# An interaction network's layer-1 sums moved to ScalarE, and its top network cut into 64-output matmuls

### What is the reference?

```python
e = jnp.stack([tbl_f[ids[:, f]] for f in range(32)], axis=1)      # (1024, 32, 16) rows of 32 tables
xk, outs = e, []
for W in (W0, W1, W2):                                            # (32, 32, 64), (32, 64, 64), (32, 64, 64)
    xk = relu(einsum('bmd,bhd,mhk->bkd', e, xk, W))               # (1024, 64, 16)
    outs.append(sum(xk, axis=2))                                  # (1024, 64)
z = concatenate(outs, axis=1)                                     # (1024, 192)
h = concatenate([z, dense_ctx], axis=1)                           # (1024, 208)
h = maximum(h @ W_top1 + b_top1, 0)                               # (1024, 512)
h = maximum(h @ W_top2 + b_top2, 0)                               # (1024, 256)
y = h @ W_top3                                                    # (1024, 1)
```

### Which lines change?

Layer 1's sums leave VectorE. ScalarE takes them from `relu` with 32 accumulating copies a step (16 in the small steps), after the top network's pieces of that step and ahead of layer 2's ReLU. Where ScalarE runs several instructions in a row, only the last signals. Each matmul of the top network's first two layers becomes two, of 64 outputs each, written to partitions 0 to 63 and 64 to 127. In its last layer 64 rows of `h2` are now the stationary operand and the weights one moving column, so the output lies over partitions and is stored with one or two DMAs a chunk, 4 bytes a partition.

```diff
             def sums(s, l):
...
                 sums(s, 0)
                 layer(s, 2, x2_ps)
-                sums(s, 1)
...
                     for b in range(ROWS_OF[s] // 2):
                         cols, at = slice(DIM * b, DIM * (b + 1)), FIRST_ROW[s] // 2 + b
-                        act.activation(relu[:, l, cols], ps[:, cols], ACT.Relu,
-                                       accum_out=z[:, l, at:at + 1]).then_inc(relu_done[l], 1)
+                        made = act.activation(relu[:, l, cols], ps[:, cols], ACT.Relu, accum_out=z[:, l, at:at + 1])
+                    made.then_inc(relu_done[l], 1)
                     return
-                if s > 0 and l < 2:
+                if s > 0 and l == 0:
                     act.wait_ge(summed[l], s)
+                if s > 0 and l == 1:
+                    act.wait_ge(act_summed1, s)
...
+            def sums1(s):
+
+                act.wait_ge(relu_done[1], s + 1)
+                for b in range(ROWS_OF[s] // 2):
+                    cols, at = slice(DIM * b, DIM * (b + 1)), FIRST_ROW[s] // 2 + b
+                    made = act.activation(spare[:, cols], relu[:, 1, cols], ACT.Copy, accum_out=z[:, 1, at:at + 1])
+                made.then_inc(act_summed1, 1)
...
                 for c, piece in PIECES.get(s, []):
                     take(c, piece)
+                sums1(s)
                 if s == LAST:
                     mlp_input(FINAL, range(2))
                 finish(s, 2)
...
+            def by_halves(ps, w, moving, first, final):
+
+                for h in range(2):
+                    made = pe.matmul(ps[MAPS * h:MAPS * (h + 1)], w[:, MAPS * h:MAPS * (h + 1)], moving, start=first,
+                                     stop=final)
+                return made
+
+            def third(c, ps):
+
+                for b in range(0, CHUNK_ROWS[c], MAPS):
+                    half_of = slice(b % P, b % P + MAPS)
+                    for k in range(H2_TILES):
+                        made = pe.matmul(ps[half_of, b // P:b // P + 1], h2[:, k, b:b + MAPS], wt3_sb[:, k:k + 1],
+                                         start=k == 0, stop=k == H2_TILES - 1)
+                return made
...
                     for k in range(H1_TILES):
-                        made = pe.matmul(x0g_ps[:, j, 0:n], wt2_sb[:, k, P * j:P * (j + 1)],
-                                         h1[:, k, 0:n], start=k == 0, stop=k == H1_TILES - 1)
+                        made = by_halves(x0g_ps[:, j, 0:n], wt2_sb[:, k, P * j:P * (j + 1)], h1[:, k, 0:n], k == 0,
+                                         k == H1_TILES - 1)
```

More of the change, by code:

```diff
@@ L134, with columns_out, outputs_before @@
 SIGNALS_OF_CHUNK = 5
-PIECES_OF_CHUNK = H1_TILES + H2_TILES + 1
+PIECES_OF_CHUNK = H1_TILES + H2_TILES
 def taken_before(s):
-    return sum(2 if piece in (FIRST_A, FIRST_B) else 1 for i in range(s) for _, piece in PIECES.get(i, []))
-def summed2_after(s):
-    return FIRST_ROW[min(s + 1, LAST)] // 2 + (1 if s == LAST else 0)
+    return sum(2 if piece in (FIRST_A, FIRST_B) else 1 for i in range(s) for _, piece in PIECES.get(i, [])
+               if piece != THIRD)
 def copies_after(s, l):
-    return 4 * sum(1 for i in range(s + 1) if pool_tiles(i, l + 1))
+    return sum(1 for i in range(s + 1) if pool_tiles(i, l + 1))
+def columns_out(c):
+    return -(-CHUNK_ROWS[c] // P)
+def outputs_before(s):
+    return sum(columns_out(c) for i in range(s) for c, piece in PIECES.get(i, []) if piece == THIRD)
 def first_column(s, j):
@@ L216, in cin_tower_kernel @@
         relu = sb("relu", [P, 3, HALF])
+        spare = sb("spare", [P, HALF])
         z = sb("z", [P, 3, BATCH // 2])
@@ L224, in cin_tower_kernel @@
         h2 = sb("h2", [P, H2_TILES, CHUNK_B])
-        y_sb = sb("y_sb", [1, CHUNK_B])
+        y_sb = sb("y_sb", [P, CHUNK_B // P])
         wt3_sb = sb("wt3_sb", [P, HID2 // P])
@@ L260, in cin_tower_kernel @@
         summed = [sem(f"summed{l}") for l in range(3)]
+        act_summed1 = sem("act_summed1")
         zt_ready = sem("zt_ready")
@@ L264, in cin_tower_kernel @@
         mlp_act = sem("mlp_act")
+        y_ready = sem("y_ready")
         stored = sem("stored")
@@ L328, in _ @@
                     sp.dma_start(dst, src).then_inc(mlp_in, 16)
-            sp.wait_ge(stored, 16 * len(CHUNKS))
+            sp.wait_ge(stored, 16 * sum(map(columns_out, range(len(CHUNKS)))))
         @block.gpsimd
@@ L403, in layer @@
                         for h in range(2):
-                            dve.wait_ge(spread_done[l - 1], 4 * s + 2 * h + 2)
+                            dve.wait_ge(spread_done[l - 1], 2 * s + h + 1)
                             product(s, n, group, x, h)
@@ L409, in sums @@
             def sums(s, l):
[L410 to L413, removed]
+                dve.wait_ge(relu_done[l], s + 1)
                 dve.tensor_reduce(z[:, l, FIRST_ROW[s] // 2:FIRST_ROW[s + 1] // 2],
@@ L451, in place_x0g @@
                     act.wait_ge(mlp_act, taken)
+                if outputs_before(s - 1) > 0:
+                    act.wait_ge(y_ready, outputs_before(s - 1))
                 act.activation(x0g_ps[:, :, 0:half(s)], x0g[:, 0:width(s)].rearrange("p (h c) -> p h c", h=2),
@@ L467, in finish @@
                         for copy in range(2):
-                            act.activation(x[MAPS * copy:MAPS * (copy + 1), h, 0:half(s)],
-                                           ps[MAPS * h:MAPS * (h + 1), 0:half(s)], ACT.Relu
-                                           ).then_inc(spread_done[l], 1)
+                            made = act.activation(x[MAPS * copy:MAPS * (copy + 1), h, 0:half(s)],
+                                                  ps[MAPS * h:MAPS * (h + 1), 0:half(s)], ACT.Relu)
+                        made.then_inc(spread_done[l], 1)
                 if l == 2 and s < LAST:
@@ L484, in finish @@
                         for copy in range(2):
-                            act.activation(x_sb[MAPS * copy:MAPS * (copy + 1), half(s) * h:half(s) * (h + 1)],
-                                           relu[MAPS * h:MAPS * (h + 1), l, 0:half(s)], ACT.Copy
-                                           ).then_inc(copied[l], 1)
+                            made = act.activation(x_sb[MAPS * copy:MAPS * (copy + 1), half(s) * h:half(s) * (h + 1)],
+                                                  relu[MAPS * h:MAPS * (h + 1), l, 0:half(s)], ACT.Copy)
+                    made.then_inc(copied[l], 1)
+            def sums1(s):
[4 more added lines that the diff above has]
+                made.then_inc(act_summed1, 1)
             def mlp_input(c, layers):
@@ L493, in mlp_input @@
                     if l == 2:
-                        act.wait_ge(relu_done[2], summed2_after(CHUNKS[c][1] - 1))
+                        act.wait_ge(relu_done[2], CHUNKS[c][1])
+                    elif l == 1:
+                        act.wait_ge(act_summed1, CHUNKS[c][1])
                     else:
@@ L518, in output @@
                 if c > 0:
[L520 to L523, removed]
+                    act.wait_ge(stored, 16 * sum(map(columns_out, range(c))))
+                for col in range(columns_out(c)):
+                    rows = min(P, n - P * col)
+                    act.activation(y_sb[0:rows, col:col + 1], ps[0:rows, col:col + 1], ACT.Copy).then_inc(y_ready, 1)
+                act.wait_ge(y_ready, sum(map(columns_out, range(c + 1))))
+                for col in range(columns_out(c)):
+                    rows = min(P, n - P * col)
+                    act.dma_start(out[first + P * col:first + P * col + rows, :], y_sb[0:rows, col:col + 1]
+                                  ).then_inc(stored, 16)
             def take(c, piece):
@@ L533, in take @@
                 else:
-                    output(c, piece + 1, x0g_ps[0:1, 1, 0:n])
+                    output(c, piece + 1, x0g_ps[:, 1, :])
             def last_chunk():
@@ L541, in last_chunk @@
                     hidden2(FINAL, j, H1_TILES + j + 1, final_ps[j][:, 0:n])
-                output(FINAL, H1_TILES + H2_TILES + 1, final_ps[2][0:1, 0:n])
+                output(FINAL, H1_TILES + H2_TILES + 1, final_ps[2])
             place_x0g(0)
@@ L576, in wait_bank @@
                     s, l = STAGES[n - 2]
-                    pe.wait_ge(relu_done[l], summed2_after(s) if l == 2 else s + 1)
+                    pe.wait_ge(relu_done[l], s + 1)
             def keep_going(x, count):
@@ L623, in mlp @@
                         if c > 0:
-                            pe.wait_ge(mlp_act, PIECES_OF_CHUNK * c)
+                            pe.wait_ge(y_ready, sum(map(columns_out, range(c))))
                     for j in range(2):
[L626 to L629, removed]
+                        ps, at = x0g_ps[:, piece, CHUNK_B * j:CHUNK_B * j + n], P * (2 * piece + j)
+                        by_halves(ps, wt1a_sb[:, at:at + P], zt_a[:, 0:n], True, False)
+                        made = by_halves(ps, wt1b_sb[:, at:at + P], zt_b[:, first:first + n], False, True)
```

(21 more changed lines are left out.)

### Where does the old version spend its time?

How to read it: one execution, slowest core, us unless ns; L and a number is a source line. 1 busy time by engine, 2 the same in 40 slices (tenths; PEclk the granted TensorE clock), 3 DMA queues, 4 the chain that set the end, 5 groups by cost and what they waited for, 6 DMA issues and landing times.

```text
span 607.7 us, 8066 instructions
## 1 busy us (share of the span) xinstructions
PE 571.6 (94%) x2710; PEld 205.2 (34%) x2710; DVE 554.5 (91%) x345; ACT 306.3 (50%) x1355; POOL 471.5 (78%) x357
## 2 busy tenths in 40 slices
PE   0789989999999999999999999999999999999997
PEld 0244322323323333333333333333333333343344
DVE  0289999999999999999999999999999999999490
ACT  0133437454547647454545747454555746453542
POOL 6777576979888888979888898888889888819260
PEclk9999999999999999999999999999999999999998
DMA  3696976868688785767778685858788685755000
GB/s 101 241 345 249 392 278 236 297 238 298 270 294 315 258 330 193 262 234 268 288 294 314 234 298 215 317 198 277 294 290 319 215 307 227 293 225 227 1 2 0
DMA packets 34788, 150.89 MB, mean 248 GB/s; under 512 B 7830, under 2 KB 15578, under 8 KB 18362
## 3 DMA queue, kind: packets, MB, share of 16 engines
q1 hardware_dynamic: 26544, 148.26, 63.7%
q0 software_dynamic: 8192, 2.11, 3.4%
q10 hardware_dynamic: 10, 0.00, 0.0%
HBM read 147.20 MB, written 3.15 MB: 247 GB/s over the span
## 4 chain that ended last, share of the span: by engine, by line
PE 52%; DVE 31%; issue 10%; DMA 3%; POOL 2%; ACT 1%; SPq 0%; DVEq 0%
PE y_ps L568 48%; DVE prod L386 30%; POOL emb L342 2%; PE x0g_ps L634 2%; DVE z L414 2%; DMA x0bc<-x_rows 1%; DMA emb<-table,row_sb 1%; PE x0g_ps L628 1%; PE x0g_ps L639 1%; PE x0g_ps L629 1%; PE x0g_ps L657 1%; DMA off_sb<-id_offset 0%; DMA x_rows<-emb 0%; ACT x_ps L468 0%; ACT h L509 0%
## 5 line engine op out<-in xcount | busy, mean ns | idle before, releaser
L386 DVE TENSOR_TENSOR prod<-x0bc,x_ps 128x2048 f32<-128x2048 f32 (+2 forms) x272 | 465.3, 1779 | 12.6 <-ACT x_ps L468 11.5
L568 PE MATMUL y_ps<-prod,w_sb 128*64 128x512 f32 (+1 forms) x1796 | 389.3, 566 | 11.6 <-DVE prod L386 10.4
L342 POOL DMA_INDIRECT emb<-table,row_sb x256 | 244.7, 956 | 66.9 <-issue 64.2
L356 POOL TENSOR_TENSOR pool_prod<-x0bc,x_sb 128x1024 f32<-128x1024 f32 x95 | 225.8, 2383 | 49.7 <-ACT x_sb L485 36.7
L568 PEld LDWEIGHTS y_ps<-prod,w_sb 128*64 128x64 f32 x1796 | 123.7, 137 | 254.2 <-issue 203.3
L475 ACT ACTIVATE relu<-y_ps 128x16 f32<-128x16 f32 x480 | 79.6, 292 | 115.6 <-PE y_ps L568 115.6
L468 ACT ACTIVATE x_ps<-y_ps 64x512 f32<-64x512 f32 (+1 forms) x136 | 74.1, 545 | 116.4 <-PE y_ps L568 113.6
L568 PE MATMUL y_ps<-pool_prod,w_sb 128*64 128x512 f32 x380 | 97.7, 594 | 0.1
L386 DVE TENSOR_TENSOR prod<-x0bc,x0g_ps 128x2048 f32<-128x2048 f32 (+1 forms) x34 | 71.8, 2152 | 17.0 <-DMA x0bc<-x_rows 15.3
L475 ACT ACTIVATION_READ_ACCUMULATOR relu<-y_ps 128x1 f32 x480 | 79.8, 318 | 0.0
L485 ACT ACTIVATE x_sb<-relu 64x512 f32<-64x512 f32 x120 | 75.4, 628 | 3.2
(11 more groups left out here) (36 smaller groups left out, 81.4 us busy)
## 6 DMA issues: line engine op xcount, KB each, us to landing
x0bc<-x_rows SPq DMA_DIRECT2D x128, 1024.0 KB, 8.0
x0g<-x_rows SPq DMA_DIRECT2D x15, 512.0 KB, 3.8
emb<-table,row_sb POOLq DMA_INDIRECT x256
x_rows<-emb SPq DMA_DIRECT2D x15, 128.0 KB
x_rows<-emb SPq DMA_DIRECT2D x17, 64.0 KB
w_sb<-w SPq DMA_DIRECT2D x2, 512.0 KB, 4.5
x0g<-x_rows SPq DMA_DIRECT2D x2, 256.0 KB, 4.4
wt_sb<-wt SPq DMA_DIRECT2D x1, 512.0 KB, 4.7
```

Source lines behind the costliest of these rows:

```text
L342: pool.indirect_dma_start(emb[:, turn, DIM * n:DIM * (n + 1)], None, table, bass.IndirectOffsetOnAxis(row_sb[:, at:at + 1], 0)).then_inc(g ...
L356: pool.tensor_tensor(pool_prod[:, n % POOL_RING, 0:width(s)], x0bc[:, tile_columns(s, j)], x[:, 0:width(s)], ALU.mult).then_inc(pool_produ ...
L386: made = dve.tensor_tensor(out, left, right, ALU.mult)
L568: made = pe.matmul(ps[MAPS * h:MAPS * (h + 1), 0:half(s)], w, moving[:, half(s) * h:half(s) * (h + 1)], start=first, stop=final)
```

### How long did it take before?

| | |
|---|---|
| time of the profiled execution, its span | 609.47 us, 607.7 us |
| TensorE busy | 571.6 us, 94% |
| VectorE busy | 554.5 us, 91% |
| ScalarE busy | 306.3 us, 50% |
| GpSimd busy | 471.5 us, 78% |
| VectorE's sums (L414), 128x512 | 31 times, 675 ns each |
| ScalarE's summing run of layer 2 (32 pairs of instructions, L475) in the step at 250 us | 250.66 to 255.7 us |
| ScalarE's wait for TensorE before that run | 8.03 us in that step, 115.6 us over 16 runs |
| GpSimd's wait for ScalarE's copy before its first product of layer 2, at 270.57 us | 0.62 us |
| the chain that ended last | PE 52%, DVE 31%, issue 10% |

### What did the forecast say?

VectorE and TensorE together were taken to bound the steps, TensorE alone the last two. The sum was 610.1 - 8.3 (steps) - 3 (TensorE) + 1.3 (ScalarE) + 0.7 (GpSimd), about 600.8 us, range 597 to 605 us.

### Faster or slower?

The kernel needs nearly the same time, 0.43% more.

The changed kernel took 611.75 us, the median of 26 runs (609.07 to 614.4); the kernel before, run beside it, 608.93 us. The ratio is 1.0043, with a 95% interval from 1.003 to 1.0056: slower by about 2.6 us, where 9 us less had been forecast. The profiled execution took 610.65 us, with a span of 608.9 us (before: 609.47 and 607.7).

The account below looks back on a forecast made before the run.

Parts of the forecast that it names:

- The last store costs nothing: End of the kernel: the prediction's sum had no term for the output's last store.
- VectorE's pace set the steps and a sum cost 0.59 us: Steps: VectorE runs without a gap at 34.34 us a step; without the 0.59 us sum it needs 33.75 us.
- 13 sums of 0.59 us and two of 0.33 would shorten the steps by 8.3 us: Steps: 13 of 64 rows at 0.59 us and two small ones at 0.33 us get shorter, 8.3 us in all.
- TensorE was the second bound of the steps: Steps: TensorE needs 34.3 us with a 2.45 us top-network piece; pieces of 1.7 us make it 33.5 us.
- At the end TensorE would give 3 us: Last two steps: TensorE alone bounds; four or five of eight pieces lie on the path, 0.7 us each, some 3 us.
- ScalarE's run would make the end 1.3 us later: End: output, ScalarE's 5.1 us run and last chunk's inputs need 6.6 us where 5.3 us are free, 1.3 us later.
- GpSimd would hold back 0.7 us: Shorter step uses up GpSimd's spare 0.6 us; it may hold back a microsecond or two; 0.7 us in the sum.
- The forecast's other side: 64-output matmuls stay at 0.215 us a record, piece 3.4 us, TensorE sole bound from step 5, about 620 us; slower: chance 0.07.

### Why was the prediction wrong?

It forecast 600.8 us, and the changed kernel took 611.75. The main cause is the last store, which had no term in the sum: cut into 64 pieces of 4 bytes it ends 6.6 us after its issue, instead of 1.5 us, with nothing left to hide it. With the last output put back alone as one row of 256 bytes, the kernel took 604.38 us, 0.994 of the kernel before instead of 1.0043. With the 64 pieces as the only change to the kernel before, that one was slower by 0.88% (5.4 us). That is about half of what the forecast missed; the other terms are below.

- **The last store costs nothing (no term in the sum): wrong, 5.1 us.** The forecast followed the new layout up to the matmul and not to the store.
- **VectorE's pace set the steps and a sum cost 0.59 us: right.** The step went from 34.34 to 33.75 us as forecast.
- **13 sums of 0.59 us and two of 0.33 would shorten the steps by 8.3 us: only half of that was left.** In the profile VectorE's products of the last layer 0 began only 4.15 us earlier (530.83 instead of 534.98). Near 327 and 465 us it stood for 1.9 and 2.4 us, which the forecast had no term for. Output stores of 256 pieces were under way beside the write of the next rows, and the load behind that write waited 11.4 us instead of 6.7; ScalarE placed the next input late, after its sums. With outputs stored as rows 0.7 us at each place were left, both times for ScalarE. What these waits cost on average is not settled: with the four earlier stores put back as well as the last one, the kernel was not clearly faster (0.9933 and 0.994), and in the profile with the last one alone put back only the first of them occurred.
- **TensorE was the second bound of the steps, so that the cheaper pieces were needed for the gain: right in price, of little weight.** A piece went from 2.45 to 1.73 us, and the pauses between 64 and 128 outputs were gone. The Trainium skill, "TensorEngine Tiling (Array Packing)", section "Key Properties", says that changing the tiling mode drains the engine; the trace agrees, with an idle time of 0.81 us ahead of the piece's loads before and 0.29 us after, the same as between other pairs of loads. But with 128 outputs a matmul and the sums moved, the steps took only 2 us more in all, though TensorE was never idle in 240 us of them. That the ring of four product groups lets TensorE fall behind without holding VectorE is the likely reason; no run changed the ring.
- **At the end TensorE would give 3 us: right in size, which is partly luck, since the place was another.** The forecast laid it on the pieces of the last two steps. About 1 us came up to the start of the last layer 2, 0.8 in that layer and 1.4 in the last chunk behind it, which the forecast had not counted; there 32 narrow matmuls took 1.98 us and the 16 wide ones 3.35.
- **ScalarE's run would make the end 1.3 us later: right in mechanism, too small.** It was 3.4 us to the ReLU. The run took 6.46 us, not the 5.1 of the run that was taken for its length: 32 pairs at about 0.2 us, where layer 2's follow at 0.16 us. Besides, 0.92 us went by in which ScalarE issued the two DMAs of the output ahead of it. With the last sum back on VectorE, and outputs as rows in both, the kernel took 601.83 us instead of 604.93.
- **GpSimd would hold back 0.7 us: not seen.** Before its first product of layer 2 it still waited for ScalarE in the faster steps, 0.22 to 0.26 us at 267, 301 and 335 us.

The sum with these sizes, steps, waits in them, TensorE at the end, ScalarE's run and the last store: -8.3 + 4.3 - 3.1 + 3.4 + 5.1 is +1.4 us, and the two profiles differ by 1.2. The timed runs differ by 2.6 us; the long store took 7.6 and 8.5 us in two other profiles, so some of that may lie in its scatter. With the outputs stored as rows and the last sum on VectorE the kernel ran at 601.83 us, 0.9887 of the one before (6.9 us less). So without the two terms that it had missed or undersized at the end, the forecast would have been near.

The forecast's other side, 64-output matmuls at no better pace than 0.215 us a record, did not happen: 16 records took 1.73 us, 0.108 each.

### What carries over to other kernels?

A change of layout that saves matmul time must be followed up to the store: where the result leaves as single elements, price the store as one of many pieces (here it ended 5.1 to 7 us later), above all the last one, which nothing covers. An engine's idle time in the middle of the kernel does not carry over to the end; work that fits under a wait in most steps lay on the path in the last one, where the engine it was taken from sat idle for 10.6 us. So decide for the last step by itself.

### What did the runs show of the hardware that was not expected?

**Small pieces.** The same 256 bytes to DRAM ended 1.5 us after the issue as one piece and 6.6, 7.6 and 8.5 us after it as 64 pieces of 4 bytes, from 64 partitions or from one. Moving the pieces is not what takes this time. Here are the DMA engines' packets of ScalarE's queue in windows of 1 us, first 603 to 604 us of the changed kernel, then 608 to 609 of the kernel before with its last store cut in one partition:

```profile
q10 hardware_dynamic: 80, 0.00, 3.9%
```

```profile
q10 hardware_dynamic: 80, 0.00, 3.7%
```

These are all the packets of the last store (80, where one piece makes 2), 1.1 to 1.5 us after its issue. The spans ended at 608.9 and 615.8 us, about 5 and 7 us later; with one piece, whose packets started at 606.9 us in the kernel before, 0.8 us later. In this time the 16 signals of the store's completion came in, from 603.8 to 608.4 us in the changed kernel (at 607.3 us, 0.4 us behind the packets, with one piece in the kernel before). So the pieces were not slow to be sent; what took long was their completion.

The Trainium skill, "DMA: Bandwidth & Descriptors", section "Specifications", gives 512 bytes as the least transfer for line rate, with a read-modify-write below. The direction agrees, but 256 bytes in one piece lie below that size too and ended in 1.5 us. So the cut into 64 pieces is what the long end goes with; whether their number or their size of 4 bytes counts no run here can tell, nor whether a read-modify-write is behind it.

**The clock at the end.** TensorE's granted clock by stretches (busy time and instructions of each engine, then PEclk), first of the kernel before, then of the one with the sums on ScalarE and 128 outputs a matmul:

```profile
597.00:600.00 3.00, 2.31 (x14) 1.11 (x10) 0.98 (x3) 0.60 (x1) 0.00 (x0) 1.00 0.00 0
600.00:603.00 3.00, 2.49 (x16) 2.35 (x17) 0.05 (x1) 0.98 (x4) 0.00 (x0) 0.84 0.00 0
603.00:606.00 3.00, 2.55 (x14) 2.07 (x13) 0.00 (x0) 0.64 (x3) 0.00 (x0) 0.50 0.00 0
```

```profile
594.00:597.00 3.00, 0.27 (x4) 0.25 (x3) 0.00 (x0) 2.90 (x24) 0.00 (x0) 1.00 0.00 0
597.00:600.00 3.00, 2.35 (x15) 2.21 (x15) 1.04 (x3) 0.95 (x3) 0.00 (x0) 0.76 0.00 0
600.00:603.00 3.00, 2.60 (x13) 2.41 (x13) 0.00 (x0) 0.77 (x3) 0.00 (x0) 0.50 0.00 0
```

Having stood between 594 and 597 us, TensorE was at half its clock, 1.2 of 2.4 GHz, before the second layer of the last chunk began at 600.86; in the kernel before the fall came 0.4 us into that layer (at 602.0). From VectorE's last sum to the output's copy the wide matmuls took 8.2 us instead of 7.0 (598.95 to 605.99). Not all of this is the pause: in the two kernels made from the one before by a change of the last store alone, TensorE stood no longer than in that one, yet the clock fell 0.6 to 0.9 us sooner after VectorE's last sum, and from this sum to the copy they took 7.4 us. With 64 outputs a matmul the same part took 5.7 us with ScalarE's late run and 4.8 us without (593.31 to 598.08). So the late run cost some 0.8 to 1.2 us in clock besides the wait itself.
